# Another order of the weight preparation in an mLSTM and channel-mix block

**Profiler page.** How to read it: one execution, slowest core, us unless ns; L and a number is a source line. 1 busy time by engine, 2 the same in 40 slices (tenths; PEclk the granted TensorE clock), 3 DMA queues, 4 the chain that set the end, 5 groups by cost and what they waited for, 6 DMA issues and landing times.

```text
span 1627.0 us, 37011 instructions
## 1 busy us (share of the span) xinstructions
PE 1594.3 (98%) x12793; PEld 1452.2 (89%) x12793; DVE 1221.1 (75%) x2834; ACT 759.6 (47%) x1793; POOL 1016.4 (62%) x1506
## 2 busy tenths in 40 slices
PE   7899999999999999999999999999999999999996
PEld 4789999999999999999999999999899999999995
DVE  4587777787777787777788777778777778777774
ACT  3454355445445445444544435544444544444541
POOL 6275656676666666565666565667565667656565
PEclk9999999999999999999999999999999999999997
DMA  7011112101112101111201112111111110111110
GB/s 243 24 34 50 46 52 52 36 25 52 49 46 52 51 11 52 49 46 52 52 23 39 49 46 52 52 31 31 49 46 51 52 40 22 52 49 46 53 37 18
DMA packets 110283, 77.60 MB, mean 48 GB/s; under 512 B 5776, under 2 KB 106528, under 8 KB 110256
## 3 DMA queue, kind: packets, MB, share of 16 engines
q1 hardware_dynamic: 109392, 76.99, 17.4%
q10 hardware_dynamic: 864, 0.27, 0.1%
HBM read 68.33 MB, written 8.91 MB: 47 GB/s over the span
## 4 chain that ended last, share of the span: by engine, by line
PE 87%; DVE 5%; DMA 1%; issue 1%; ACT 1%; POOL 1%; SPq 0%; POOLq 0%; DVEq 0%; ACTq 0%
PE ring L814 14%; PE ring L816 13%; PE ring L815 13%; PE ring L893 9%; PE ring L895 9%; PE ring L894 9%; PE num_ps L941 5%; PE sc_ps L909 4%; PE num_ps L931 3%; PE ring L918 2%; PE sc_ps L951 2%; PE ring L808 2%; PE ring L962 2%; DVE mixed L1398 1%; PE ring L864 1%
## 5 line engine op out<-in xcount | busy, mean ns | idle before, releaser
L1186 ACT ACTIVATE dec<-dec,cols_aw 128x128 f32<-128x128 f32 x512 | 156.6, 391 | 96.0 <-DMA dec<-row_scratch 95.9
L1262 POOL TENSOR_SCALAR_AFFINE_SELECT dec<-dec 128x1024 f32<-128x1024 f32 x64 | 70.2, 1097 | 180.6 <-ACT dec L1186 180.6
L1268 POOL TENSOR_TENSOR sr<-sr,mhg_all 128x512 f32<-128x512 f32 x64 | 86.4, 1350 | 134.9 <-DVE sk L1515 134.9
L814 PE MATMUL ring<-xc_hi,wk_hi 128*128 128x256 f32 x512 | 146.4, 286 | 0.0
L814 PE MATMUL ring<-xc_hi,wq_hi 128*128 128x256 f32 x512 | 143.8, 281 | 0.0
L816 PE MATMUL ring<-xc_hi,wq_lo 128*128 128x256 f32 x512 | 143.8, 281 | 0.0
L815 PE MATMUL ring<-xc_lo,wq_hi 128*128 128x256 f32 x512 | 143.8, 281 | 0.0
L815 PE MATMUL ring<-xc_lo,wk_hi 128*128 128x256 f32 x512 | 143.8, 281 | 0.0
L816 PE MATMUL ring<-xc_hi,wk_lo 128*128 128x256 f32 x512 | 143.7, 281 | 0.0
L1194 ACT ACTIVATE k_w<-sr 128x512 f32<-128x512 f32 x64 | 39.9, 623 | 204.1 <-DVE sr L1500 204.1
L1254 POOL TENSOR_TENSOR base<-base,xa 128x512 f32<-128x512 f32 x32 | 41.3, 1292 | 132.5 <-DVE xa L1480 132.5
(11 more groups left out here) (264 smaller groups left out, 5573.1 us busy)
## 6 DMA issues: line engine op xcount, KB each, us to landing
dec<-row_scratch SPq DMA_DIRECT2D x128, 256.0 KB, 4.1
g_all<-row_scratch SPq DMA_DIRECT2D x64, 256.0 KB, 4.1
xin<-in_L_attn_x_dram SPq DMA_DIRECT2D x32, 256.0 KB, 2.7
out_dram<-base SPq DMA_DIRECT2D x64, 128.0 KB, 2.2
stage<-in_L_attn_W_v_dram SPq DMA_DIRECT2D x1, 1024.0 KB, 8.1
stage<-in_L_attn_W_o_dram SPq DMA_DIRECT2D x1, 1024.0 KB, 11.3
stage<-in_L_attn_W_q_dram SPq DMA_DIRECT2D x1, 1024.0 KB, 13.5
stage<-in_L_attn_W_k_dram SPq DMA_DIRECT2D x1, 1024.0 KB, 15.7
```

Of the source, the lines that this page charges most:

```text
L814: pe.matmul(dst, w[0], act[0], start=first, stop=False, skip_group_check=True)
L1186: ins = nc.scalar.activation(dec[c][:, j, i, :], dec[c][:, j, i, :], ACT.Exp, scale=-1.0, bias=cols_aw[:, c, hd:hd + 1])
L1262: nc.gpsimd.affine_select(out=d, in_=d, compare_op=ALU.is_ge, fill=0.0, base=0, pattern=[[0, H], [1, T]], channel_multiplier=-1).then_inc( ...
L1268: nc.gpsimd.tensor_tensor(sr[c][:], sr[c][:], mhg_all[:], ALU.mult).then_inc(gain_ready, 1)
```

**Old kernel.**

| what | value |
|---|---|
| median of 3 runs | 1626.49 us (1626.31 to 1627.01) |
| profiled execution | 1628.76 us, span 1627.0 us |
| TensorE busy | 1594.3 us, 98% of the span |
| VectorE / ScalarE / GpSimd busy | 1221.1 / 759.6 / 1016.4 us |
| first matmul of the main program | 60.34 us |
| TensorE busy before that | 45.15 us |
| up weight `ul` | issued at 0.79 us, 3.6 us to landing |
| v's weight | issued at 1.83 us, 8.1 us to landing |

**Task.**

```python
xn = layernorm(x)                      # x: 16 x 512 x 256, float32
# attention part
a = layernorm(xn) * ln_g + ln_b
x_t = a @ W_up_l.T + b_up_l            # 256 -> 512
r_t = a @ W_up_r.T + b_up_r
x_c = silu(causal_conv_along_features(x_t, conv_w, conv_b))   # 4 taps
x_skip = x_c @ W_skip.T + b_skip
q = x_c @ W_q.T + b_q;  k = (x_c @ W_k.T + b_k) / 8;  v = x_t @ W_v.T + b_v
i, f = soft_cap(x_c @ W_i.T + b_i), soft_cap(x_c @ W_f.T + b_f)
o = sigmoid(x_t @ W_o.T + b_o)
h = o * mlstm_scan(q, k, v, i, f)      # 8 heads of 64
attn = ((layernorm_by_head(h) * mh_g + mh_b + x_skip) * silu(r_t)) @ W_down.T + b_down + xn
# channel mix
xr = mu_r * xn + (1 - mu_r) * previous_row(xn);  xk = the same with mu_k
ffn = sigmoid(xr @ F_r.T) * (square(relu(xk @ F_k.T)) @ F_v.T)
out = xn + attn + ffn
```

**Change tried.** The list of turns is put in another order. The up weight's two turns stand first and the small vectors third; o's four transposes come together, followed by both transposes of x; v's second product comes behind these. Three of q's turns come before o's first product instead of two. r's two turns go ahead of o's bias product, and s's last turn behind it. The waits on the small vectors, which were "one turn is emptied", now name the vectors' own turn. The low parts of the mixed x are made ahead of k's third turn instead of its second.

```diff
--- before.py
+++ after.py
@@ -273,14 +273,14 @@
             def turns(last, *whats):
                 return [(what, int(which), last) for what, which in (w.split(":") for w in whats)]
 
-            TURNS = turns("dve", "vec:0", "ult:0", "ult:1") + turns("act", "wt_v:0", "wt_v:1", "wt_v:2", "wt_v:3")
-            TURNS += turns("dve", "bl:0") + turns("split", "fold_v:0") + turns("act", "wt_o:0", "wt_o:1")
-            TURNS += turns("split", "xa:0") + turns("act", "wt_o:2", "wt_o:3") + turns("split", "fold_v:1")
-            TURNS += turns("mix", "xf:0") + turns("split", "wt_q:0", "wt_q:1") + turns("dve", "bl_t:0")
-            TURNS += turns("split", "fold_o:0", "wt_q:2", "wt_q:3", "wt_k:0")
-            TURNS += turns("split", "fold_o:1", "wt_k:1", "wt_k:2", "wt_k:3") + turns("dve", "bias_v:0")
-            TURNS += turns("split", "wt_s:0", "wt_s:1", "wt_s:2", "wt_s:3") + turns("dve", "bias_o:0")
-            TURNS += turns("split", "wt_r:0", "wt_r:1", "wt_if:0", "wt_d:0") + turns("dve", "bias_r:0")
+            TURNS = turns("dve", "ult:0", "ult:1", "vec:0") + turns("act", "wt_v:0", "wt_v:1", "wt_v:2", "wt_v:3")
+            TURNS += turns("dve", "bl:0") + turns("split", "fold_v:0")
+            TURNS += turns("act", "wt_o:0", "wt_o:1", "wt_o:2", "wt_o:3") + turns("split", "xa:0") + turns("mix", "xf:0")
+            TURNS += turns("split", "fold_v:1", "wt_q:0", "wt_q:1", "wt_q:2") + turns("dve", "bl_t:0")
+            TURNS += turns("split", "fold_o:0", "wt_q:3", "wt_k:0", "wt_k:1")
+            TURNS += turns("split", "fold_o:1", "wt_k:2", "wt_k:3", "wt_s:0") + turns("dve", "bias_v:0")
+            TURNS += turns("split", "wt_s:1", "wt_s:2", "wt_r:0", "wt_r:1") + turns("dve", "bias_o:0")
+            TURNS += turns("split", "wt_s:3", "wt_if:0", "wt_d:0") + turns("dve", "bias_r:0")
             TURNS += turns("split", "wt_d:1", "wt_fr:0", "wt_fk:0", "wt_fv:0") + turns("dve", "conv_bias:0")
 
 
@@ -403,9 +403,8 @@
 
                 front_scale(pool, 0)
                 pool.wait_ge(small_loaded, 64)
-                pool.wait_ge(prep_dve, 1)
+                pool.wait_ge(prep_dve, dve_count[turn_of("vec")])
                 for j in range(KD):
-                    pool.wait_ge(prep_dve, dve_count[turn_of("ult", j)])
                     convolve(ult[:, j, :])
                     link(nc.gpsimd.tensor_scalar(fold[:], fold[:], lng[:, j:j + 1], 0.0, ALU.mult, ALU.add))
                     link(nc.gpsimd.tensor_scalar(wc[0][:, j, :], fold[:], 1.0, 0.0, ALU.mult, ALU.add))
@@ -448,7 +447,7 @@
                     if last == "split":
                         dst, scale = split_target(what, k, 0)
                         if what in ("fold_v", "fold_o", "wt_r"):
-                            act.wait_ge(prep_dve, 1)
+                            act.wait_ge(prep_dve, dve_count[turn_of("vec")])
                         nc.scalar.activation(dst, split_source(what, bank), ACT.Copy, scale=scale).then_inc(prep_hi, 1)
                         continue
                     w = wt if what == "wt_v" else wt2
@@ -544,7 +543,7 @@
 
                 def small_vectors():
 
-                    dve.wait_ge(prep_dve, 1)
+                    dve.wait_ge(prep_dve, dve_count[turn_of("vec")])
                     for k in range(KD):
                         nc.vector.tensor_scalar(lnb_rep[:, k, :], ones[:], lnb[:, k:k + 1], None,
                                                 ALU.mult).then_inc(ln_b_ready, 1)
@@ -591,7 +590,7 @@
                         x_stats(dve, 0)
                     if (what, k) == ("fold_v", 0):
                         first_normalise()
-                    if (what, k) == ("wt_k", 1):
+                    if (what, k) == ("wt_k", 2):
                         first_mix_low()
                     if what == "bias_v":
```

**Forecast.** TensorE was taken to bound the kernel (98% busy), with preparation savings coming off one for one: 0.4 + 1.7 + 0.8 + 2.0 = 4.9 us, 1626.5 - 4.9 = 1621.6 us. Predicted 1621.5 us, range 1619.0 to 1624.2 us.

**Outcome.** Run time stayed within half a per cent, down by 0.27%.

The changed kernel took 1622.83 us (median of 9 runs, 1621.60 to 1625.13) against 1627.07 us for the kernel before (median of 9 runs, 1626.31 to 1628.26). The ratio is 0.9973 with a 95% interval from 0.9964 to 0.9982, so between 2.9 and 5.9 us shorter. The profiled execution took 1625.13 us, the longest of the nine, with a span of 1623.4 us.

A forecast was written before the change was run, and what follows sets the result against it.

The forecast's parts named there:

- the middle: Around o's first product: the x turn needing the mixing moves before a 3.6 us product, removing the 1.7 us wait.
- The waits: TensorE's preparation waits: 1.7 us for the mixed x and 2.2 us for r's low part both go.
- the end: Before r's bias product: r ahead of o's bias removes the 2.2 us wait, perhaps leaving 0.2 us; counted 2.0 us.
- The case against the gain: Clock drops twice, four o turns holding banks cost 3 us: 1627 us, no faster; chances 0.17 within 0.2%, 0.03 slower.
- The start: Up weight's transposes run inside the first 8.3 us wait; 0.4 us gained, mostly from LayerNorm statistics reached sooner.
- The low clock: On o's first product, 5.40 us against 3.70 us: losing the preceding gap might gain 1.7 us; half counted, 0.8 us.
- The sum: Whole preparation: 0.4 + 1.7 + 0.8 + 2.0 = 4.9 us, main program at about 55.4 us instead of 60.34 us.

**Why the prediction was right in sum and wrong in one step.**

**Main cause.** TensorE's two waits inside the preparation, 1.7 us for the mixed x and 2.2 us for r's low part, were taken away by the new order. That shortens the preparation because the list of turns is one serial chain through TensorE. With r put back behind o's bias product alone, the 2.18 us wait returned, r's bias product began 2.25 us later and the kernel took 1625.95 us, ratio 0.9993 [0.9983, 1.0002]. With the new middle added to a kernel that had only the new start, r's bias product began 1.8 us sooner; the whole time of these two, 1625.95 us and 1626.42 us, is the same within the noise, so that the middle's part is shown by the traces and not by the times. The changed kernel went from 1627.07 us to 1622.83 us, ratio 0.9973 [0.9964, 0.9982], and in a second series from 1627.46 us to 1624.41 us, ratio 0.9977 [0.9968, 0.9987].

**The waits: right.** The mixing of x was expected to hide behind a product of 3.6 us and to give 1.7 us. R's earlier place was expected to give 2.0 us. From v's first product to o's first product the time went from 13.76 to 12.44 us, 1.32 us less; from the end of o's first product to r's bias product it fell by another 2.54 us. One turn of q, 0.43 us of transposes, had moved from the second part into the first, so for the same work the middle gave 1.32 + 0.43 = 1.75 us and the end 2.54 - 0.43 = 2.11 us. The end still has a wait of 0.3 us for a bank, where 0.2 us had been allowed for. The case against the gain had four turns of o in a row hold banks up for 3 us; they cost one wait of 0.3 us.

**The start: wrong.** The prediction counted 0.4 us of gain from the up weight's transposes inside the first wait, most of it from LayerNorm statistics that VectorE reaches sooner. The statistics ended 2.9 us sooner and gave nothing, and the start lost 1.7 us: v's first product began at 16.55 us instead of 14.83 us, and in the four other profiles with this start and nothing filled in it at 16.19 to 16.71 us. In each of the eight profiles the up weight's eight transposes, which stand at the start, took 421 to 428 ns each in the mean (428 before, 424 in the changed kernel), where the eight from 18.27 us on in the kernel before took 272 ns. Before, work was unbroken from 8.33 us, and the pace changed inside v's transposes: those up to 12.4 us took 421 ns in the mean, the last five, up to 13.1 us, 273 ns. After, the up weight's transposes began at 4.73 us, but idle stretches of 1.1 and 2.0 us followed. All of v's transposes were slow (420 ns in the mean, 3.67 us instead of 2.99 us), and so was most of the product behind them (953 ns a record in the mean instead of 592 ns, 3.20 us instead of 1.88 us). The groups of instructions from 4 to 17 us, in the changed kernel:

```profile
L521 PE MATMUL ring<-ident,stage 128*128 128x128 f32 x16 | 3.7, 420 | 2.0 <-DMA stage<-in_L_attn_W_v_dram 2.0
L480 PE MATMUL ring<-ult,lnb_rep 128*128 128x512 f32 x4 | 3.2, 953 | 0.0
L466 PE MATMUL ring<-ident,ul 128*128 128x128 f32 x8 | 1.9, 424 | 4.7 <-DMA ul<-in_L_attn_W_up_l_dram 4.7
```

And with its idle stretches filled:

```profile
L524 PE MATMUL ring<-ident,stage 128*128 128x128 f32 x16 | 2.0, 276 | 0.3 <-DMA stage<-in_L_attn_W_v_dram 0.3
L469 PE MATMUL ring<-ident,ul 128*128 128x128 f32 x8 | 1.9, 424 | 4.4 <-DMA ul<-in_L_attn_W_up_l_dram 4.4
L483 PE MATMUL ring<-ult,lnb_rep 128*128 128x512 f32 x4 | 1.9, 592 | 0.0
```

That the idle stretches are the cause is shown by filling them: with idle transposes there, v's transposes took 1.97 us, v's first product began at 13.82 us, the main program at 53.44 us instead of 56.43 us, and the kernel took 1620.75 us. That the half pace at the start is the clock level of the stretches at 0.50 is read from the durations: in such a stretch, with r put back, a transpose took 421 ns as well. The profile's view showed the granted clock as 1.00 from 8 to 13 us because it counts time without an entry in the clock record (the trace's list of clock levels and their times) as full speed. The record's first entry stands at 12.48 us before the change, at 16.17 and 15.04 us in two profiles of the changed kernel, and at 7.61 us with the idle stretches filled, each time where the durations change. The other sign was in the durations themselves: 2.99 us for v's 16 transposes, where 12 later ones took 1.47 us.

The weight loads show the same two paces. In the kernel before, those of v's transposes took 230 ns in the mean up to 12.4 us, and those of the later transposes 140 to 141 ns; in the stretch at 0.50 with r put back they took 230 ns again. Beside the 1.00 that is listed next to 421 ns the record has no entry, and the entries that it has agree with the durations.

**The low clock: counted at half, and not settled.** The stretch at clock 0.50 that lay on o's first product (5.40 us instead of 3.70 us) was counted at half, 0.8 us, because it followed a gap and might find another. O's product then took 3.70 us, but in the first profile of the changed kernel the stretch followed the gap before the main program and cost 1.6 us there, so next to nothing was gained. In a second profile of the same kernel it didn't come, and the first store of output was issued at 111.50 us instead of 113.05 us. In the kernel before, with the 1.7 us gap filled, it stood not at 29 us but at 53 us, behind the wait of 2.18 us, and the kernel kept its time (1627.06 us). So in each profile that has it, it stood behind a gap. A gap isn't enough for it: with the new start alone there were gaps of 1.69, 2.18 and 1.48 us and no stretch behind any. For that reason single profiles don't show that taking a gap away takes the stretch away, and the 1.7 us on o's product may be chance: the gap ahead of it was left in place there, and the stretch was missing all the same.

**The sum.** Forecast: 0.4 + 1.7 + 0.8 + 2.0 = 4.9 us, and the main program at 55.4 us. Measured to the start of the main program: -1.72 at the start, 1.75 in the middle, 1.70 from o's product at full clock, 2.11 at the end and 0.07 behind it, 3.91 us, at 56.43 us. The time fell by 4.24 us in the first series, to 1622.83 us. In a second series the same kernel took 1624.41 us, 3.1 us below the kernel before, just past the upper bound of 1624.2 us. The start, counted as 0.4 us of gain where it lost 1.7 us, is the step that failed. It was partly covered by the stretch on o's product, which was counted at 0.8 us and by the main program's start had given 1.70 us. That the sum came out near is in part luck: the miss at the start, 2.1 us, is half of the change's whole effect, and the 1.70 us that covered most of it may be chance. What decides in a single execution whether a gap is followed by the stretch was not found. The 1.3 us that the profiled pair differs by in the main program and at its end has no cause that these runs show.

**What to carry to other kernels.**

Where one engine works through a list in order and others empty its banks, put a turn whose emptying is long ahead of a long product, and a turn whose result is needed soon one product earlier: two such moves gave 1.75 and 2.11 us here. Starting TensorE earlier gained nothing here, as the next inputs weren't there and it stood still for 1.1 and 2.0 us, and it cost: 3.6 us of earlier start ended as 1.7 us lost, until idle transposes kept TensorE working. Divide the durations of equal instructions at the start by those later on (421 by 273 ns here) before pricing such a start, and don't count a low-clock stretch that follows a gap as gained while there are gaps behind it: here it began at 29.5 us in the profile before, and in others at 53.4, 53.9 and 57.1 us, behind later gaps.

**What was not expected of the hardware.**

- TensorE's half pace at the start, 421 ns a transpose instead of 273 ns, stands in rows whose granted clock is 1.00, because the clock record of the trace has no entry there. It ended near 12.5 us in the kernel before, where work was unbroken from 8.33 us, and near 16.2 us, inside the small product that began at 13.52 us, in the changed kernel, where work before 10.05 us had been broken up.
- 16 idle transposes before 10 us moved the main program 3.0 us ahead (53.44 us against 56.43 us), and the five runs of that kernel lay within 0.31 us, where the ten runs of the repeated changed kernel lay within 5.1 us. Its profile had no stretch at 0.50 ahead of the end.
- The stretch at 0.50 lasted some 3.4 us each time (the shortfall of the granted clock adds up to 1.7 us in each of the four profiles that have it), cost 1.4 to 1.7 us, and came at most once ahead of the end of the kernel in each of eight profiles: in four it followed a gap of 1.5 to 2.2 us, and in four it didn't come.
